# Loading W's first four parts in a row, with three gathers of A moved to another queue

## The edit

SP issues W's parts (0, 1), (0, 2) and (0, 3) with nothing between them. ACT reads six batch numbers instead of three into registers. It still issues first halves for batches 3 to 5 only, and now the second halves for batches 0 to 5. One semaphore counts these six. SP still gathers its own three first halves.

```diff
--- before.py
+++ after.py
@@ -179,7 +179,7 @@
         a_loaded = sem("a_loaded")
         a_first = sem("a_first")
         a_pooled = sem("a_pooled")
-        a_later = [sem(f"a_later{i}") for i in range(3)]
+        a_later = [sem(f"a_later{i}") for i in range(2)]
         be_loaded = sem("be_loaded")
         eg_loaded = sem("eg_loaded")
         tables_loaded = sem("tables_loaded")
@@ -240,7 +240,7 @@
             eng.dma_start(a_raw[:, p:p + 1, columns, :], A[bass.ds(index, 1), :, columns].rearrange("a p c r -> p a c r")).then_inc(loaded, 16)
 
         def wait_later(eng):
-            for i, batches in enumerate((SP_GATHERS, ACT_GATHERS, POOL_GATHERS)):
+            for i, batches in enumerate((SP_GATHERS + ACT_GATHERS, POOL_GATHERS)):
                 eng.wait_ge(a_later[i], 16 * len(batches))
 
         def pack_a(first, end, copy):
@@ -274,10 +274,7 @@
                 gather_a(sp, b, index, FIRST_HALF, a_first if b == SP_GATHERS[0] else a_loaded)
 
             sp.wait_ge(w_loaded[0], 16)
-            load_w(0, 1)
-            for b, index in numbers:
-                gather_a(sp, b, index, SECOND_HALF, a_later[0])
-            for s in range(2, QUARTERS):
+            for s in range(1, QUARTERS):
                 load_w(0, s)
 
             def load_b(b):
@@ -358,7 +355,7 @@
 
             pool.wait_ge(a_first, 16)
             for b, index in numbers:
-                gather_a(pool, b, index, SECOND_HALF, a_later[2])
+                gather_a(pool, b, index, SECOND_HALF, a_later[1])
 
             pool.wait_ge(tables_loaded, 16 * N_TABLES)
 
@@ -393,8 +390,8 @@
         @block.scalar
         def _(act):
             act.wait_ge(ids_loaded, 16)
-            numbers = load_ids(act, ACT_GATHERS)
-            for b, index in numbers:
+            numbers = load_ids(act, SP_GATHERS + ACT_GATHERS)
+            for b, index in numbers[len(SP_GATHERS):]:
                 gather_a(act, b, index, FIRST_HALF, a_loaded)
 
             act.wait_ge(warm_ready, 1)
@@ -402,7 +399,7 @@
 
             act.wait_ge(a_first, 16)
             for b, index in numbers:
-                gather_a(act, b, index, SECOND_HALF, a_later[1])
+                gather_a(act, b, index, SECOND_HALF, a_later[0])
             act.wait_ge(a_loaded, 16 * (BATCH - len(POOL_GATHERS) - 1))
             act.wait_ge(a_pooled, 16 * len(POOL_GATHERS))
             def pack(s):
```

## The program it belongs to

```python
B_req = B[adapter_ids]
A_req = A[adapter_ids]
Bx = jnp.einsum('bni,bri->bnr', x, B_req)
y = jnp.einsum('bnr,bor->bno', Bx, A_req)          # 8 x 512 x 2048

result = jnp.einsum('bnd,od->bno', y, W_base) + b_base
probs = softmax(jnp.einsum('bnd,ed->bne', y, W_gate))
# route_w: the two largest of 8 probs, divided by their sum, the rest 0
h = jnp.einsum('bnd,erd->bner', y, A_ffn)
delta = jnp.einsum('bner,eor->bno', h * route_w[..., None], B_ffn)
out = x + result + delta
```

## Baseline

| | before |
|---|---|
| median of three runs, us | 241.65 |
| profiled execution, us | 240.04 |
| its span, us | 238.4 |
| PE (TensorE) busy, us | 229.6 (96%) |
| DVE (VectorE) busy, us | 128.6 (54%) |
| ACT (ScalarE) busy, us | 35.3 (15%) |
| mean DMA rate over the span, GB/s | 372 |

### Its profile

The page is one execution under the profiler, slowest core; times in us unless marked ns, Lnnn a source line. Parts: engine busy times, 40 slices in busy tenths (PEclk is TensorE's granted clock), DMA queues, the critical chain, the costliest instruction groups (busy, mean ns, idle before and its releaser), DMA issues.

```text
span 238.4 us, 2965 instructions
## 1 busy us (share of the span) xinstructions
PE 229.6 (96%) x1135; PEld 93.9 (39%) x1135; DVE 128.6 (54%) x268; ACT 35.3 (15%) x68; POOL 23.2 (10%) x50
## 2 busy tenths in 40 slices
PE   7899999999999999999999998999999999999993
PEld 3334753433443343344342432343234344344441
DVE  0101320200745464394783990996199479669983
ACT  2110103221300410102301104410431011011000
POOL 2101010001002000100020020012001201101000
PEclk9999999999999999999999999999999999999998
DMA  5999999999999999999999999999988995924997
GB/s 192 308 393 422 417 417 418 428 415 419 419 418 422 423 416 428 421 426 423 367 351 425 425 426 427 421 388 342 356 311 331 293 426 208 396 114 176 380 405 271
DMA packets 16576, 88.57 MB, mean 372 GB/s; under 512 B 2290, under 2 KB 5490, under 8 KB 6578
## 3 DMA queue, kind: packets, MB, share of 16 engines
q1 hardware_dynamic: 10514, 58.00, 61.2%
q0 software_dynamic: 4160, 29.62, 30.1%
q10 hardware_dynamic: 1888, 0.75, 1.2%
HBM read 54.82 MB, written 33.55 MB: 371 GB/s over the span
## 4 chain that ended last, share of the span: by engine, by line
PE 74%; DMA 16%; DVE 5%; SPq 1%; issue 1%; ACT 1%; DVEq 0%; ACTq 0%
PE out_ps L717 27%; PE g_ps L655 16%; PE g_ps L717 14%; DMA m_sb<-WT 13%; PE bx_ps L684 9%; DMA out<-m_sb 4%; PE out_ps L670 2%; PE out_ps L665 2%; PE tok_ps L732 2%; DVE m_sb L603 1%; PE bx_ps L700 1%; DVE x_sb L603 1%; DVE z_sb L594 1%; SPq L240 1%; ACT m_sb L438 1%
## 5 line engine op out<-in xcount | busy, mean ns | idle before, releaser
L717 PE MATMUL out_ps<-zt_sb,m_sb 128*128 128x512 f32 x168 | 77.8, 597 | 0.5 <-DVE x_sb L603 0.5
L603 DVE SCALAR_TENSOR_TENSOR x_sb<-out_ps,bias_sb,x_sb 128x512 f32<-128x512 f32 x74 | 53.3, 747 | 15.2 <-PE out_ps L717 11.6
L655 PE MATMUL g_ps<-m_sb,a_sb 128*128 128x512 f32 x128 | 57.4, 597 | 1.5 <-DVE a_sb L248 1.0
L717 PEld LDWEIGHTS out_ps<-zt_sb,m_sb 128*128 128x128 f32 x168 | 31.0, 190 | 40.3 <-issue 34.1
L717 PE MATMUL g_ps<-zt_sb,m_sb 128*128 128x512 f32 x86 | 41.9, 599 | 1.1 <-ACT m_sb L438 1.1
L655 PEld LDWEIGHTS g_ps<-m_sb,a_sb 128*128 128x128 f32 x128 | 23.5, 190 | 30.7 <-issue 29.1
L603 DVE SCALAR_TENSOR_TENSOR x_sb<-g_ps,bias_sb,x_sb 128x512 f32<-128x512 f32 x37 | 27.2, 748 | 12.8 <-PE g_ps L717 11.0
L684 PE MATMUL bx_ps<-x_sb,b_sb 128*32 128x512 f32 x224 | 26.0, 595 | 0.0
L717 PEld LDWEIGHTS g_ps<-zt_sb,m_sb 128*128 128x128 f32 x86 | 15.7, 190 | 21.2 <-issue 17.6
L388 POOL DMA_DIRECT2D out<-x_sb x24 | 12.8, 532 | 98.8 <-DVE x_sb L603 98.8
L438 ACT ACTIVATE m_sb<-out_ps 128x512 f32<-128x512 f32 x28 | 14.5, 603 | 25.2 <-PE out_ps L670 23.6
(11 more groups left out here) (80 smaller groups left out, 99.6 us busy)
## 6 DMA issues: line engine op xcount, KB each, us to landing
x_sb<-xT SPq DMA_DIRECT2D x28, 1024.0 KB, 15.4
out<-x_sb POOLq DMA_DIRECT2D x24, 1024.0 KB, 9.4
m_sb<-WT SPq DMA_DIRECT2D x16, 1024.0 KB, 12.0
out<-x_sb SPq DMA_DIRECT2D x7, 512.0 KB, 3.6
m_sb<-xT SPq DMA_DIRECT2D x3, 1024.0 KB, 18.1
out<-m_sb POOLq DMA_DIRECT2D x3, 1024.0 KB, 9.2
m_sb<-EgT SPq DMA_DIRECT2D x1, 1088.0 KB, 11.4
be_sb<-BeT SPq DMA_DIRECT2D x1, 1024.0 KB, 13.2
```

Source lines behind the costliest of these rows:

```text
L603: dve.scalar_tensor_tensor(out=x, in0=out_bank[OUT_BANK[n]][:, :], scalar=bias_sb[:, c:c + 1], in1=x, op0=ALU.add, op1=ALU.add).then_inc(o ...
L655: mm = pe.matmul(g_ps[q % 2][:, :], a_sb[:, c, :, :].rearrange("p b r -> p (b r)"), w_ring[:, s, i, :], start=(c == 0), stop=(c == CH - 1))
L717: pe.matmul(out_bank[OUT_BANK[n]][:, :], m_sb[:, b // STRIPS, c // QC, b % STRIPS, (c % QC) * P:(c % QC + 1) * P], zt_sb[:, b % Z_SLOTS, : ...
```

## On the chip

Run time went up by 6.0%.

The changed kernel takes 255.03 us (median of 4 runs, 254.27 to 255.46), the kernel before in the same comparison 241.01 us; the ratio is 1.0602, with a 95% interval of 1.0562 to 1.0642. The profiled execution of after took 254.94 us with a span of 253.3 us, 14.9 us longer than the span before.

A forecast was written before the change was run, and what follows sets the result against it. TensorE was taken to bound the kernel, busy in 229.6 of 238.4 us. 241.65 + 7.6 (late third strip) + 1.0 (slower passes after the idle time) = 250.2 us, range 245.5 to 252.5.

The forecast's parts named there:

- Where the loss would act: Last half of A, its pack, third strip's start: 7.6 us later (23.7 instead of 16.1), reaching the end almost whole.
- the small tables behind the gathers: Tables behind the gathers in ACT's queue: move by the same amount, in step with the product, costing no more.
- The price of one gather: ACT's queue while W streams: 2.7 us per request of 128 rows, read from block8 and rank_desc, assumed for gathers too.
- The step that failed: ACT's queue: three added gathers cost 8.1 us, counted at 7.8, after 15.2 us; last half of A lands near 23.0.
- W's parts in a row: SP's queue: W's third part issued about 1.6 us earlier, which returns at most 0.29 us of TensorE's idle time.
- The clock: TensorE after nearly 8 us idle: slower passes; the idle start had cost 1.7 us more, of which 1.0 was counted.
- The way to the other side: ACT's gathers share engines freely, halves land by 15.2 us, 0.29 us returned: 241.4 us; chance of within 1%: 0.08.

## Afterwards

### Why the prediction was wrong, point by point

**The main cause.** Six second halves of A on ACT's queue had to go beside an unbroken stream on SP's queue, W and two tables between its parts, one each 2.7 us, and the last landed at 28.2 us, where the last of three had landed at 15.2. TensorE, which nothing else held back, started the third strip of the first product at 28.83 us instead of 16.11 (12.72 us) and then ran at 1.2 GHz for a while (2.29 us more). With W's third part asked for only when the halves had landed, and all else as changed, the sixth half landed at 13.4 us and the kernel took 243.4 us instead of 255.0 (240.2 before the change).

**Where the loss would act: right.** The forecast put it on the last half of A, the pack and the start of the third strip, and said that TensorE would carry it to the end nearly whole. 12.72 + 2.29 = 15.0 us stand against 14.9 us between the spans. That the small tables behind the gathers would cost nothing more held too; TensorE has no new wait for them.

**The price of one gather: right.** 2.7 us was read from two small tables in the trace before; six halves landed 13.5/5 = 2.7 us apart. It is the time of 8 rows of W and 8 of A on each of 16 transfer engines: (1024 + 64) KB at the 416 GB/s measured between 17 and 20 us make 2.68 us. With rows of W half as long the last halves came 1.5 us apart, and (512 + 64) KB at the 400 GB/s measured there from 17.4 to 21.9 us make 1.47. So the queues take turns, row against row. Equal shares alone would leave open how many rows make a turn; the records of single packets settle it. Those of 17 to 20 us, chained end to start to 16 transfer engines, have a packet of ACT's queue directly before 134 of SP's 137 long rows (8 KB of W, 8.5 KB of a table). The Trainium skill, "DMA: Bandwidth & Descriptors", section "Queues, rings and completion order", says that each transfer engine goes round-robin between the queues that have work for it, and that it drains a whole packet of several descriptors before it switches. The round-robin agrees with these records; the size of the turn doesn't: by measurement it is one row of each queue, 8 KB of W against 512 bytes of A.

**The step that failed: how many gathers pay this price.** The forecast counted the three added ones, 7.8 us, on top of the third half's landing at 15.2 us in the kernel before, and took W's parts in a row as a gain of at most 0.29 us. Three more in the queue did cost 28.2 - 20.0 = 8.2 us in the changed kernel. But the third in the queue already landed at 20.0 us instead of 15.2: W in a row cost the first three 4.8 us, which the forecast put at nothing. Two of three had paid little before: they landed at 12.0 and 12.7 us, 5.1 and 5.2 us after issue, because SP asked for its three gathers in between and so for W's third part only at 8.43 us. From 11 to 12 us its queue then carried no row of W at all, and 281 packets of ACT's queue passed; in the changed kernel 45 passed in that stretch. The change took this pause away. With ACT's gathers back to three but W still in a row, the third landed at 21.6 us instead of 15.2, the third strip started 6.1 us late, and the kernel took 247.3 us; an estimate from the 20.0 us above puts 1.6 us of this down to the three gathers that GpSimd's queue had been given. With six on ACT's queue but a pause of SP until 8.80 us, the strip started 5.7 us late and the kernel took 247.4 us. So the start of the third strip was forecast 5.1 us too early (7.6 us late instead of 12.72).

**The clock: right in kind, too small.** TensorE's first ten passes after its idle start had shown 1.7 us of loss, and 1.0 of it was counted; the 13 us gap brought the granted clock to 0.50, and 24 passes took 12.86 us instead of 10.57, 2.29 us, 1.3 more than was counted. Runs with gaps of 4.5 to 6.2 us paid 1.5 to 2.9 us; a gap of 2.6 us cost nothing. The Trainium skill, "TensorE: Matmul & The Clock Gate", section "What's actually happening", names 1.2 GHz as the clock of an idle engine. The 0.50 granted from 20 us on agrees.

**The way to the other side: fell.** Halves that share the transfer engines freely and all land by 15.2 us were the case for 241.4 us. Beside an unbroken W they took turns with rows of 8 KB, and the last half landed at 28.2 us.

**What stays open.** A pause alone let three halves pass; the same pause with two requests of B in SP's queue let four pass. In the kernel before, the gap in W's rows held SP's own small rows too. How much of what that kernel gained came from these rows, and how much from the pause, isn't settled between these single runs.

### What to carry to other kernels

A small request on a second queue is not cheap because it is small: while another queue streamed long rows here, each of its rows waited for one of those, so count rows for each transfer engine, not bytes. Before requests are moved out of a stream, look at what they and the pause that they make let through on the other queues, and price all requests there anew, not only the added ones. Ask for a load that is needed first well before the stream that it would share the engines with.

### What the runs showed that was not expected

A pause of SP of about 2.3 us in a queue that is otherwise full (the second part asked for at 6.19 us, the third at 8.80 instead of 6.48) moved the last half from 28.2 to 21.2 us and the time from 255.0 to 247.4. GpSimd's queue carried gathers beside the same stream at less cost than ACT's: with W in a row and five halves on it they landed 0.9 us apart, in packets of eight rows, while ACT's landed 2.7 to 3.1 us apart, in packets of one. The cost of a clock drop did not grow with the gap: 24 passes took 13.18 us after a gap of 4.5 us and 12.10 us after one of 6.2 us.
